# Gated expert products in PSUM, and RMS factors from the LayerNorm's own power, in a two-layer decoder

**Profiler page.** How to read it: one execution, slowest core, us unless ns; L and a number is a source line. 1 busy time by engine, 2 the same in 40 slices (tenths; PEclk the granted TensorE clock), 3 DMA queues, 4 the chain that set the end, 5 groups by cost and what they waited for, 6 DMA issues and landing times.

```text
span 317.2 us, 5008 instructions; the slowest of 8 cores (315.3 to 317.2 us)
## 1 busy us (share of the span) xinstructions
PE 249.1 (79%) x1940; PEld 206.8 (65%) x1948; DVE 195.2 (62%) x381; ACT 134.6 (42%) x286; POOL 108.5 (34%) x116
## 2 busy tenths in 40 slices
PE   0576189399696998889997689899589977969893
PEld 0324036286486998789987666668479976837562
DVE  0057655567339697798886156986549780484663
ACT  0331153437246567656731346665333332134340
POOL 1070300220438873366540413005839770000200
PEclk9979679879859899999999799999969995999999
DMA  7999500000005325533970970000000000000000
GB/s 174 311 339 329 209 3 0 2 1 2 0 0 199 99 104 199 198 123 113 344 285 2 331 264 3 0 2 2 0 0 2 0 3 0 2 0 3 0 0 33
DMA packets 4007, 29.20 MB, mean 92 GB/s; under 512 B 656, under 2 KB 1424, under 8 KB 2192
## 3 DMA queue, kind: packets, MB, share of 16 engines
q1 hardware_dynamic: 3984, 28.89, 26.8%
HBM read 28.62 MB, written 0.26 MB: 91 GB/s over the span
## 4 chain that ended last, share of the span: by engine, by line
PE 46%; DVE 28%; issue 8%; ACT 8%; DMA 4%; POOL 3%; SPq 1%; POOLq 0%; DVEq 0%; ACTq 0%
PE ps L1377 9%; DVE big_r L1451 6%; DMA small<-in_small 4%; PE ps L907 4%; PE ps L1682 4%; PE ps L758 3%; PE ps L1697 3%; PE ps L1392 3%; PE ps L868 2%; PE ps L1587 2%; DVE work L1729 2%; PE ps L1593 2%; POOL stat L232 2%; DVE work L1069 2%; DVE work L1448 2%
## 5 line engine op out<-in xcount | busy, mean ns | idle before, releaser
L1377 PE MATMUL ps<-big_r,mid_r 128*128 128x256 f32 x384 | 52.8, 300 | 7.4 <-DVE mid_r L1485 6.6
L1377 PEld LDWEIGHTS ps<-big_r,mid_r 128*128 128x128 f32 x384 | 50.7, 207 | 9.3 <-DVE mid_r L1485 7.8
L1485 POOL TENSOR_TENSOR mid_r<-big,mid_r 128x1024 fp32r<-128x1024 f32 x15 | 36.8, 2466 | 10.2 <-ACT mid_r L1480 9.8
L1451 DVE TENSOR_TENSOR big_r<-work,big_r 128x256 fp32r<-128x256 f32 x32 | 38.2, 1199 | 0.9 <-ACT big_r L1429 0.3
L232 POOL TENSOR_TENSOR stat<-stat,tables 128x1 f32<-128x1 f32 x10 | 5.5, 549 | 95.6 <-DVE stat L227 95.6
L1480 ACT ACTIVATE mid_r<-big 128x1024 fp32r<-128x1024 f32 x24 | 25.2, 1051 | 0.2 <-DMA big<-in_experts 0.2
L1392 PE MATMUL ps<-mid_r,big_r 128*128 128x256 f32 x192 | 24.2, 283 | 0.0
L1392 PEld LDWEIGHTS ps<-mid_r,big_r 128*128 128x128 f32 x192 | 23.6, 192 | 0.0
L1448 DVE TENSOR_TENSOR work<-work,ps 128x256 f32<-128x256 f32 x32 | 13.3, 417 | 14.1 <-ACT work L1424 10.7
L1429 ACT ACTIVATE big_r<-work 128x256 fp32r<-128x256 f32 x32 | 13.3, 415 | 19.5 <-DVE work L1448 19.4
L1062 DVE TENSOR_REDUCE scores_max<-ps 128x16 f32<-128x1024 f32 x10 | 12.2, 1222 | 13.6 <-PE ps L807 9.4
(11 more groups left out here) (234 smaller groups left out, 505.2 us busy)
## 6 DMA issues: line engine op xcount, KB each, us to landing
big<-in_experts SPq DMA_DIRECT2D x8, 1536.0 KB, 8.1
big<-in_latent SPq DMA_DIRECT2D x2, 2048.0 KB, 15.9
big<-in_latent SPq DMA_DIRECT2D x1, 2560.0 KB, 11.4
big<-in_ffn SPq DMA_DIRECT2D x1, 2048.0 KB, 20.1
big<-in_early SPq DMA_DIRECT2D x1, 1544.0 KB, 16.6
big<-in_latent SPq DMA_DIRECT2D x1, 1536.0 KB, 10.0
small<-in_small SPq DMA_DIRECT2D x1, 964.5 KB, 12.0
big<-in_early SPq DMA_DIRECT2D x1, 768.0 KB, 6.7
```

The source lines that it names most:

```text
L1377: mm = pe.matmul(ps[:, 2 * n + m % 2, 0:GT], w[:, kc * I + m * P:kc * I + (m + 1) * P], x_parts[:, b, kc, c * GT:(c + 1) * GT], start=y + ...
L1451: dve.tensor_tensor(hidden[:, us, 1, m - 1], h_full[:, (m - 1) % 2], hidden[:, us, 0, m - 1].bitcast(F32), ALU.subtract).then_inc(moe.h_lo ...
L1485: eng.tensor_tensor(piece_of(w_parts[e % 2][:, 1], n), piece_of(raw[e % 2], n), piece_of(w_parts[e % 2][:, 0], n).bitcast(F32), ALU.subtra ...
```

**Old kernel.**

| what | value |
|---|---|
| time, median of 3 runs | 320.16 us (319.4 to 336.39) |
| the profiled execution: time, span of its slowest core | 318.96 us, 317.2 us |
| busy: PE, DVE, ACT, POOL | 249.1 (79%), 195.2 (62%), 134.6 (42%), 108.5 us (34%) |
| products into `h_full`, DVE L1448, x32 | 13.3 us, mean 417 ns (403 to 423) |
| low parts of hidden tiles, DVE L1451, x32 | 38.2 us, mean 1199 ns (410 to 2315) |
| low parts of weights, DVE L1485, x9 | 10.8 us, mean 1213 ns |
| low parts of weights, POOL L1485, x15 | 36.8 us, mean 2466 ns |
| chain that ended last, shares of PE, DVE, ACT, POOL | 46%, 28%, 8%, 3% |
| LayerNorm: power POOL L232, pass DVE L238 to SBUF | 549, 411 ns |
| RMS: mean DVE L258, scaled pass DVE L269 | 152, 349 ns |
| quantising: DVE L1877, L1880, L1889, L1891, L1894 | 486, 420, 352, 294, 294 ns |

**Task.**

```python
x = _layernorm(x + linear_attention(x))
x = _layernorm(x + cross_attention(x, ctx))     # begins with _rms_norm(x, q_norm_w), EPS 1e-5
x = _layernorm(x + ffn0(x))                     # _rmsnorm(x, w_ln1), attention, then
                                                # _rmsnorm(x, w_ln2) and 8 experts, the best 2 weighted:
    hg = einsum('eih,th->eti', Wg, x_flat); hu = einsum('eih,th->eti', Wu, x_flat)
    y = einsum('ehi,eti->eth', Wd, silu(hg) * hu)
x = _layernorm(x + grouped_attention(x))
x = _layernorm(x + latent_attention(x, ctx))
x = _layernorm(x + ternary_ffn(x)):             # _rmsnorm(x, norm_weight), EPS 1e-6, then
    gamma = maximum(max(abs(x), -1), 1e-8)
    x_q = clip(round(x * 127 / gamma), -127, 127)
```

**Modification.** The product `h_full` goes to PSUM banks 6 and 7 instead of SBUF. Before the sublayers that follow with an RMS norm (after linear, cross and latent attention), VectorE writes a second column beside `var + eps`, namely `var * (1 + e) + LN_EPS * e`, and GpSimd takes the power of both columns in one instruction; `(x - mean)` times the second result is the RMS-normed tile, so the square, the mean, the second power and the pass over the normed tile go, as do the copies of X by GpSimd and ScalarE. VectorE makes the RMS tile first, then X. In the last block the weighing by `f_nw` and the maximum use `x - mean` and no longer wait for the power; the scale joins a column, rounding and clipping share passes (for the second tile the lower clip moves into the copy from PSUM, which VectorE now does in place of ScalarE).

```diff
         def dve_norm_stats(L, unit, slot):
             nc.vector.tensor_scalar(stat_cols(slot, 10), stat_cols(slot, 9), LN_EPS, None, ALU.add).then_inc(L.s.eps.sem, 1)
+            if L.next_eps:
+                nc.vector.tensor_scalar(stat_cols(slot, 11), stat_cols(slot, 9), 1.0 + L.next_eps, LN_EPS * L.next_eps, ALU.mult,
+                                        ALU.add).then_inc(L.s.eps.sem, 1)
         def pool_rstd(L, unit, slot):
-            wait_done(nc.gpsimd, L.s.eps, unit)
-            nc.gpsimd.tensor_tensor(stat_cols(slot, 11), stat_cols(slot, 10), T.negsq, ALU.pow).then_inc(L.s.rstd.sem, 1)
+            n = 2 if L.next_eps else 1
+            wait_done(nc.gpsimd, L.s.eps, unit, n)
+            nc.gpsimd.tensor_tensor(stat_cols(slot, 24, n), stat_cols(slot, 10, n), T.negsq.broadcast_to([P, n]),
+                                    ALU.pow).then_inc(L.s.rstd.sem, 1)
+        def dve_norm_rms(L, unit, slot, to):
+            wait_done(nc.vector, L.s.rstd, unit)
+            nc.vector.tensor_scalar(to, xn[:, slot].rearrange("p (a c) -> p a c", a=2), stat_cols(slot, 8), stat_cols(slot, 25),
+                                    ALU.subtract, ALU.mult).then_inc(L.s.xo.sem, 1)
...
 # linear attention, VectorE
-            def post3(i, k):
-                dve_mean_square(lin, u, k)
-            def post4(i, k):
-                wait_done(dve, s.rr, u)
-                dve.tensor_scalar(XT[:, :, bass.ds(u * P, P)], xn[:, k].rearrange("p (a c) -> p a c", a=2),
-                                  stat_cols(k, 14), None, ALU.mult).then_inc(s.xo.sem, 1)
+            def post2(i, k):
+                dve_norm_rms(lin, u, k, XT[:, :, u * P:(u + 1) * P])
+                dve_norm(lin, u, k)
             pipelined(dve, PAIRS // 2, 2, [
-                (post4, 5), (divide, 2), (bias_kv, 0), (low, 0), (post3, 4), (keep_heads, 1), (post1, 3), (elu, 0),
-                (lambda i, k: dve_norm(lin, 2 * i + k, k), 3)])
+                (divide, 2), (bias_kv, 0), (low, 0), (keep_heads, 1), (post1, 3), (elu, 0), (post2, 3)])
...
 # other attentions, VectorE (ScalarE's square and GpSimd's RMS power go likewise)
-            if L.norm:
+            if L.kind == "cross":
+                stages += [(post(lambda p, slot: dve_norm_rms(L, p, slot, two(xo[:, slot], D))), g.out)]
+            if L.kind in ("cross", "self1"):
                 stages += [(post(lambda p, slot: dve_norm(L, p, slot)), g.out)]
+            if L.kind == "latent":
+                stages += [(post(ffn_weigh), g.out)]
...
 # experts
-        h_full = wk.kbd[:, 0:2 * GT].rearrange("p (b n) -> p b n", b=2)
+        h_full = ps[:, 6:8, 0:GT]
...
 # last block: weigh and maximum, then quantise
-            dve.scalar_tensor_tensor(out=xw[:, slot], in0=X[:, p, :], scalar=stat_cols(slot, 14), in1=SM.f_nw, op0=ALU.mult,
+            wait_done(dve, latent.s.aggr, p)
+            dve.scalar_tensor_tensor(out=xw[:, slot], in0=xn[:, slot], scalar=stat_cols(slot, 8), in1=SM.f_nw, op0=ALU.subtract,
                                      op1=ALU.mult).then_inc(s.xw.sem, 1)
...
-            dve.tensor_scalar(stat_cols(slot, 17), stat_cols(slot, 16), 1e-8, None, ALU.max).then_inc(s.gam.sem, 1)
+            wait_done(dve, latent.s.rstd, p)
+            dve.tensor_scalar(stat_cols(slot, 17), stat_cols(slot, 16), stat_cols(slot, 25), 1e-8, ALU.mult, ALU.max).then_inc(s.gam.sem, 1)
...
-            dve.tensor_scalar(xw[:, slot], xw[:, slot], 127.0, stat_cols(slot, 18), ALU.mult, ALU.mult).then_inc(s.q1.sem, 1)
+            dve.tensor_scalar(stat_cols(slot, 19), stat_cols(slot, 18), 127.0, stat_cols(slot, 25), ALU.mult,
+                              ALU.mult).then_inc(s.inv_gam.sem, 1)
+            dve.tensor_scalar(xw[:, slot], xw[:, slot], stat_cols(slot, 19), ROUND, ALU.mult, ALU.add).then_inc(s.q1.sem, 1)
             wait_done(dve, s.q1, p)
-            dve.tensor_scalar(xw[:, slot], xw[:, slot], ROUND, ROUND, ALU.add, ALU.subtract).then_inc(s.q2.sem, 1)
-            dve.tensor_scalar(xo[:, slot], xw[:, slot], 127.0, -127.0, ALU.min, ALU.max).then_inc(s.xo.sem, 1)
+            if p:
+                dve.tensor_scalar(xo[:, slot], xw[:, slot], ROUND, 127.0, ALU.subtract, ALU.min).then_inc(s.xo.sem, 1)
+            else:
+                dve.tensor_scalar(xw[:, slot], xw[:, slot], ROUND, None, ALU.subtract).then_inc(s.q2.sem, 1)
+                dve.tensor_scalar(xo[:, slot], xw[:, slot], 127.0, -127.0, ALU.min, ALU.max).then_inc(s.xo.sem, 1)
+            dve_norm(latent, p, slot)
...
 # last block, order on VectorE
-            run_ffn((ffn_mean_square, 1), (ffn_quantize, 1), (low_part, 0), (add, 0), (low_part, 1), (norm, 0), (add, 1), (norm, 1))
+            run_ffn((ffn_quantize, 1), (low_part, 0), (copy_x, 1), (add, 0), (low_part, 1), (norm, 0), (add, 1), (norm, 1))
```

More of the change, by code:

```diff
@@ L234, in dve_norm @@
+            wait_done(nc.gpsimd, L.s.eps, unit, n)
+            nc.gpsimd.tensor_tensor(stat_cols(slot, 24, n), stat_cols(slot, 10, n), T.negsq.broadcast_to([P, n]),
+                                    ALU.pow).then_inc(L.s.rstd.sem, 1)
         def dve_norm(L, unit, slot):
             wait_done(nc.vector, L.s.rstd, unit)
-            own = L.kind in ("lin", "cross")
-            nc.vector.tensor_scalar(xn[:, slot] if own else X[:, unit, :], xn[:, slot], stat_cols(slot, 8), stat_cols(slot, 11),
-                                    ALU.subtract, ALU.mult).then_inc((L.s.xn if own else L.s.x_stored).sem, 1)
@@ L241, in pool_store_x @@
-        def pool_store_x(L, unit, slot, pair):
[L243 to L247, removed]
+            nc.vector.tensor_scalar(X[:, unit, :], xn[:, slot], stat_cols(slot, 8), stat_cols(slot, 24), ALU.subtract,
+                                    ALU.mult).then_inc(L.s.x_stored.sem, 1)
@@ new lines, in dve_norm_rms @@
+        def dve_norm_rms(L, unit, slot, to):
+            wait_done(nc.vector, L.s.rstd, unit)
+            nc.vector.tensor_scalar(to, xn[:, slot].rearrange("p (a c) -> p a c", a=2), stat_cols(slot, 8), stat_cols(slot, 25),
+                                    ALU.subtract, ALU.mult).then_inc(L.s.xo.sem, 1)
+        def pool_store_x(L, unit, slot, pair):
+            wait_done(nc.gpsimd, L.s.y, unit)
+            nc.gpsimd.tensor_tensor(X[:, pair, :], X[:, pair, :], xn[:, slot], ALU.add).then_inc(L.s.x_stored.sem, 1)
@@ L249, in act_square @@
         def act_square(L, unit, slot):
-            wait_done(nc.scalar, L.s.xn if L.norm else L.s.y, unit)
+            wait_done(nc.scalar, L.s.y, unit)
             wait_freed(nc.scalar, L.s.xtr if L.transposes else L.s.xo, unit, 2)
@@ L325, in wait_sublayer @@
                 wait_done(eng, L.s.xo, PAIRS - 1)
-        lin = named(kind="lin", bias_x=True, norm=True, rms=1e-5, transposes=False, router=False, xt_scale=None, twice=False,
+        lin = named(kind="lin", bias_x=True, norm=True, rms=1e-5, transposes=False, router=False, xt_scale=None, twice=False, next_eps=1e-5,
                               s=sems("lin", POST + " q_psum kv_psum qb kb vb low ex qk kvz kvz_masked att "
@@ L358, in lin_pool @@
             pipelined(pool, PAIRS // 2, 2, [
-                (lambda i, k: pool_rms(lin, 2 * i + k, k), 5),
-                (lambda i, k: pool_rstd(lin, 2 * i + k, k), 4),
-                (lambda i, k: pool_store_x(lin, 2 * i + k, k, 2 * i + k), 4)])
+                (lambda i, k: pool_rstd(lin, 2 * i + k, k), 4)])
         def lin_pe():
@@ L466, in copy_att @@
                 act.activation(avT[:, k], ps[:, 7, 256:512].rearrange("p (a t) -> p a t", a=2), ACT.Copy).then_inc(s.anT.sem, 1)
-            pipelined(act, PAIRS // 2, 2, [(lambda i, k: act_square(lin, 2 * i + k, k), 4), (bias_q, 0), (lambda i, k: k or cross_keys_act(), 0), (exponent, 0),
+            pipelined(act, PAIRS // 2, 2, [(bias_q, 0), (lambda i, k: k or cross_keys_act(), 0), (exponent, 0),
                                             (copy_att, 2)])
@@ L534, in post1 @@
                 dve_norm_stats(lin, u, k)
-            def post3(i, k):
+            def post2(i, k):
                 u = 2 * i + k
-                wait_freed(dve, lin.s.xo, u, 1)
-                dve_mean_square(lin, u, k)
-            def post4(i, k):
-                u = 2 * i + k
-                wait_done(dve, s.rr, u)
-                dve.tensor_scalar(XT[:, :, bass.ds(u * P, P)], xn[:, k].rearrange("p (a c) -> p a c", a=2),
-                                  stat_cols(k, 14), None, ALU.mult).then_inc(s.xo.sem, 1)
+                dve_norm_rms(lin, u, k, XT[:, :, u * P:(u + 1) * P])
+                dve_norm(lin, u, k)
             pipelined(dve, PAIRS // 2, 2, [
-                (post4, 5), (divide, 2), (bias_kv, 0), (low, 0), (post3, 4), (keep_heads, 1), (post1, 3), (elu, 0),
-                (lambda i, k: dve_norm(lin, 2 * i + k, k), 3)])
+                (divide, 2), (bias_kv, 0), (low, 0), (keep_heads, 1), (post1, 3), (elu, 0), (post2, 3)])
```

(75 more changed lines are left out.)

**Effect.** Change in run time: +1.3%.

The median of five executions is 323.68 us (321.29 to 325.62); the kernel before, five executions too by now, keeps its median of 320.16 us. The ratio to the kernel before is 1.0128 with a 95% interval of 1.0096 to 1.0159: slower by 1.3%, less than 2%. The profiled execution took 323.68 us, its slowest core 321.9 us.

A forecast was written before the change was run, and what follows sets the result against it. TensorE's next expert was taken to wait for GpSimd's and VectorE's weight subtractions. 2.8 + 1.85 + 1.35 + 0.95 = 6.95 us saved, taken as 6.4 for waits, gave 313.8 us, range 309.5 to 317.

The forecast's parts named there:

- the way named to the other side: Experts and joints: VectorE's longer wait in its weight subtraction delays the next products 1 us per expert, added passes eat gains: 322 us.
- The experts gain 0.4 us each, 2.8 in all: Mixture of experts: VectorE's weight subtraction starts about 0.3 us earlier, GpSimd runs 0.1 us shorter; 0.4 us for each of seven.
- The two first sublayers gain 1.85 and 1.35 us: Normalisations lose a square, mean, power and pass: second sublayer's transposes come 1.85 us sooner, first sublayer's end gains 1.35 us.
- The last block gains 0.95 us: Last quantisation: saved passes worth over 2 us, but the 0.38 us copy moves behind VectorE's 1.28 us low part; 0.95 us counted.

**Why the prediction was wrong.**

**The main cause.** The change shortens TensorE's waits in the experts (on a core at full clock those for the weight subtraction fell from 7.1 to 3.9 us in all), and with it pairs of cores are held at a granted clock of 0.81 from the first experts on, some to the end of the experts and others until late in the query projection. In the profiled execution a core that kept full clock took 306.5 us and the slowest core, at 0.81, took 321.9 us with the same program; the metric is the slowest core. Over all executions whose clocks are known, 42 of 92 pairs of cores had the low clock (a mean over the execution of 0.86 or less) with the change, in 20 of 23 executions, against 12 of 112 pairs, in 10 of 28, before. In the three executions of the change without such a pair it took 313.16, 313.83 and 313.88 us, where the kernel before took 319 to 322. That the low clock made the time is shown by this; what in the change brings the low clock is shown in part only.

**The step that failed.** The prediction added up durations at the clock that the kernel before was granted, and so put a change of the clock at nothing, without a reason. It forecast 313.8 us as the sum of saved instructions and shorter waits; those terms held in the main, and the sum was met where the clock held. Nothing in the sum, in the range (309.5 to 317) or in the way named to the other side (VectorE held longer in its weight subtraction and by added passes, 322 us) spoke of TensorE's clock. The measured time comes near that 322 us by another cause.

**The terms one by one**, on cores at full clock or ahead of the low clock:
- *The experts gain 0.4 us each, 2.8 in all, not the 25 us that VectorE is freed of.* Right. The low part from PSUM takes 0.42 us beside a busy GpSimd, but VectorE then stands in its weight subtraction, which reads SBUF only: 2.69 us instead of 1.21, until GpSimd ends. The time between two experts fell from 9.65 to 9.11 us and the stage from 83.2 to 80.0 us (core 3, both kernels). The Trainium skill, GPSIMD Engine Reference, section Specifications, says that GpSimd's SBUF interfaces are shared with VectorE and contended by its instructions with two SBUF inputs; the traces agree, 0.41 to 2.32 us with two SBUF inputs before and 0.41 to 0.43 us with one input from PSUM after.
- *The two first sublayers gain 1.85 and 1.35 us.* Right in size, not shown one by one. The experts start at 84.8 instead of 88.0 us in the median of the eight cores, 3.2 us sooner; with the normalisations alone, in two profiled executions, it was about 86.1, only 1.9 us sooner. The 1.85 was reckoned too high: the 2.80 us from the last power to the transposes, less the extra column, the power and the pass that stay (0.15, 0.56 and 0.35 us), leave 1.74. It measured about 1.5: 1.19 us instead of 2.80, with 0.14 us for the extra column ahead of it and a power that takes 0.70 us for two columns.
- *The last block gains 0.95 us though over 2 us of passes go*, because the copy moved behind VectorE's 1.28 us low part. Right: the last stage took 46.7 instead of 47.8 us, and the copy starts as the low part ends.

With the normalisations alone, executions without a low pair took 316.3 us in the median, and with the products in PSUM alone 316.6, against 320.6 before: 4.3 us, near the 4.15 forecast for the sublayers and the last block, and 4.0 us, over the 2.8 forecast for the experts. The two do not add up: the whole change, with 313.8, gained 6.8 us there, where the sum was 6.95. That the total came out so near is in part luck.

**What the low clock cost.** In the profiled execution the slowest core lost 15.4 us to the core at full clock. Of these 1.9 came ahead of the experts, before the low clock, and 1.7 in the experts (81.7 against 80.0 us), as TensorE's waits there took up most of the slower matmuls. Then the clock stays low: in the grouped attention TensorE was busy 59.6 instead of 46.8 us and the stage took 68.3 instead of 58.8, in the query projection 39.9 instead of 37.6. Of the 9.5 us in the grouped attention 3.7 were lost not at 0.81 but at 0.50, to which the slow core fell at about 220 us while the other did the same work at 1.00; why it fell there is open. So the gain of 0.5 us per expert was paid back in stages that the change does not touch.

**Is it the missing gap?** In part. With the whole change and TensorE made to wait 1.9 us before each of seven experts, 2 of 24 pairs had the low clock; the change without that wait, on the same chip, had 20 of 32, and the kernel before 4 of 40. The products still went to PSUM in that run, so their traffic alone is not the cause. With the products back in SBUF, which brings the old wait back (6.3 us in all, against 3.9 with the change), it was 2 of 40 pairs, 2 of 24 on the chip where the change beside it had 9 of 24. Both runs say that the low clock goes with TensorE's shorter waits, not by what measure; the first also has more VectorE work and is slower. Against the gap as the only cause stand the products alone in PSUM, with the normalisations as before: TensorE waited about as little in the experts (4.5 us), yet 10 of 52 pairs had the low clock, on that chip 6 of 28. What the normalisations add, when alone they had 2 of 40, stays open. Putting back a wait of 0.55 us left 3 low pairs of 20, on a chip where the change itself had only 2 of 16 and was faster, ratio 0.9825; that tells nothing. Why one pair falls and another keeps its clock in the same execution stays open too; the cores that fell were different ones from execution to execution.

The Trainium skill, TensorE: Matmul & The Clock Gate, Part 1, describes a peak-current limiter that takes a whole die to 13/16 of the clock, which is 0.8125. The traces agree on the level, 0.81. They differ on the die: here pairs fell, cores 0 and 1 at 0.81 while cores 2 and 3 of the same die kept 1.00. Budgeted by that page, the kernel before would run at 0.81 as well, which only 12 of its 112 pairs did.

**What to carry to other kernels.**

On all eight cores, take the granted clock as part of the forecast: a change that shortens TensorE's last waits can cost clock in stages that it does not touch, so give that case a chance and a price (here cores of the change at the low clock had a median span of 318.3 us, the others 308.8). Read the span and clock of each core before any engine's row; equal programs with different spans and clocks point to the clock and not to the code. Freeing an in-order engine of a wait is worth only what its next wait leaves: VectorE's low parts took 25 us less here, 9.5 us of that came back in its weight subtraction (20.3 instead of 10.8 us in all), and 3 us reached TensorE.

**What had not been expected of the hardware.**

The granted clock has a level of 0.81, and pairs of cores (0 and 1, 2 and 3, 4 and 5, 6 and 7) go to it together, in every execution in which it was seen: 71 pairs of 340 over all kernels. In the profiled execution core 7 stayed at 0.81, apart from stretches at 0.50, from about 100 to 258 us, also through the grouped attention, where TensorE was busy only 59.6 of 68.3 us; on core 4 the clock was back from about 180 us on. How often it happened differed between chips: the same change had 2 low pairs of 16 on one and 29 of 56 on another.
